# Routed experts in tiles of 200 slots, with the second product's weights standing and its result turned back

**Profile.** How to read it: one execution, slowest core, us unless ns; L and a number is a source line. 1 busy time by engine, 2 the same in 40 slices (tenths; PEclk the granted TensorE clock), 3 DMA queues, 4 the chain that set the end, 5 groups by cost and what they waited for, 6 DMA issues and landing times. The chain is left out here.

```text
span 679.5 us, 14214 instructions
## 1 busy us (share of the span) xinstructions
PE 617.1 (91%) x4611; PEld 488.2 (72%) x4612; DVE 387.4 (57%) x1087; ACT 315.3 (46%) x864; POOL 144.8 (21%) x159
## 2 busy tenths in 40 slices
PE   3888989997889899999999999989999997899897
PEld 1456666774745799999999896658888886535675
DVE  3477887887242222222222223758898875498666
ACT  1675666664221122222222223469999983465100
POOL 2252333302044460000000006620100020082000
PEclk9999999999699999999999999989999997899899
DMA  7172222024922159786955516876698810300000
GB/s 219 51 201 55 76 66 56 23 70 159 397 96 68 53 190 274 216 247 202 320 179 178 179 31 185 263 199 121 133 173 164 164 41 1 122 21 0 15 20 21
DMA packets 63628, 89.16 MB, mean 131 GB/s; under 512 B 18889, under 2 KB 56058, under 8 KB 63322
## 3 DMA queue, kind: packets, MB, share of 16 engines
q1 hardware_dynamic: 51576, 56.95, 30.7%
q10 hardware_dynamic: 8194, 20.79, 9.7%
q0 software_dynamic: 3808, 10.78, 5.7%
HBM read 67.49 MB, written 17.94 MB: 126 GB/s over the span
## 5 line engine op out<-in xcount | busy, mean ns | idle before, releaser
L1030 PEld LDWEIGHTS bank<-xgT,w 128*128 128x128 f32 x1008 | 115.3, 192 | 9.0 <-issue 8.3
L1030 PE MATMUL bank<-xgT,w 128*128 128x128 f32 x1008 | 116.6, 276 | 5.5 <-issue 5.4
L986 ACT ACTIVATE gel_e<-bank,b 128x128 f32<-128x128 f32 x126 | 39.5, 364 | 136.6 <-PE bank L1030 136.6
L1006 DVE SCALAR_TENSOR_TENSOR act_e<-bank,b,gel_e 128x128 f32<-128x128 f32 x126 | 38.4, 347 | 96.5 <-ACT gel_e L986 96.5
L1269 ACT ACTIVATE ys<-xn,least 112x375 f32<-112x375 f32 x128 | 76.6, 602 | 1.2 <-DVE least L1351 0.8
L1351 DVE CUSTOM_DVE_ANT_0 xn<-bank,bias 112x375 f32<-112x375 f32 x128 | 65.5, 545 | 13.1 <-PE bank L1478 11.7
L540 DVE TENSOR_TENSOR attn<-attn,keep 125x448 f32<-125x448 f32 x96 | 63.7, 724 | 11.3 <-ACT attn L510 11.0
L1485 PE MATMUL bank<-const,ys 112*125 112x112 f32 x384 | 62.6, 273 | 0.1
L1485 PEld LDWEIGHTS bank<-const,ys 112*125 112x125 f32 x384 | 60.8, 192 | 1.6 <-issue 0.6
L510 ACT ACTIVATE attn<-bank 125x448 f32<-125x448 f32 x96 | 45.2, 545 | 30.6 <-PE bank L638 30.4
L1038 PE MATMUL bank<-w,act_e 128*128 128x256 f32 x252 | 57.9, 379 | 0.0
(11 more groups left out here) (251 smaller groups left out, 1012.4 us busy)
## 6 DMA issues: line engine op xcount, KB each, us to landing
w<-in_L_ffn_We ACTq DMA_DIRECT2D x10, 1536.0 KB, 6.8
w<-in_L_ffn_We SPq DMA_DIRECT2D x12, 768.0 KB, 6.8
ks<-keys SPq DMA_DIRECT2D x24, 375.0 KB, 6.3
ctxT<-in_ctxT SPq DMA_DIRECT2D x16, 375.0 KB, 3.9
keys<-halves SPq DMA_DIRECT2D x8, 750.0 KB, 6.0
xg<-zeros SPq DMA_DIRECT2D x7, 512.0 KB, 10.3
qd<-queries SPq DMA_DIRECT2D x60, 56.0 KB, 7.3
w<-in_L_ffn_We SPq DMA_DIRECT2D x2, 1536.0 KB, 9.0
```

The source lines that it names most:

```text
L986: ins = act.activation(gel[:, c, i, :], m.bank[c][:, (2 + i) * SLOT:(3 + i) * SLOT], ACT.Gelu, bias=m.b1[:, u, HM + 2 * c + i:HM + 2 * c + ...
L1006: ins = dve.scalar_tensor_tensor(out=act_e[:, 2 * c + i, :], in0=m.bank[c][:, i * SLOT:(i + 1) * SLOT], scalar=m.b1[:, u, 2 * c + i:2 * c ...
L1030: mm = pe.matmul(m.bank[c][:, i * SLOT:(i + 1) * SLOT], m.w1[:, u, k, part * 128:(part + 1) * 128], m.xgT[:, k, :], start=k == 0, stop=k = ...
```

**Old kernel.**

| | kernel before |
|---|---|
| time, median of 3 runs | 682.03 us |
| the profiled execution's own time | 681.17 us |
| its span | 679.5 us |
| TensorE busy (matmul) | 617.1 us, 91% |
| TensorE busy (weight loads) | 488.2 us, 72% |
| VectorE busy | 387.4 us, 57% |
| ScalarE busy | 315.3 us, 46% |
| mean granted TensorE clock | 0.977 |
| first matmul of the expert phase starts | 231.03 us |
| last addition of b2 in the expert phase starts | 407.37 us |

**Task.**

```python
def _L0_ffn_ref(x, Ws1, bs1, Ws2, bs2, We1, be1, We2, be2, Wr, br):
    D, E, HS, HR, TAU = 256, 12, 2 * 256, 3 * 256, 1.5
    def _geglu(h):
        a, g = jnp.split(h, 2, axis=-1)
        return a * jax.nn.gelu(g, approximate=False)
    xf = x.reshape(-1, D)
    ys = _geglu(xf @ Ws1 + bs1) @ Ws2 + bs2
    logits = (xf @ Wr + br) / TAU
    top_val, top_idx = jax.lax.top_k(logits, 2)
    top_w = jax.nn.softmax(top_val, axis=-1)
    w = jnp.einsum('nke,nk->ne', jax.nn.one_hot(top_idx, E), top_w)
    h = jnp.einsum('nd,edh->enh', xf, We1) + be1[:, None, :]
    yE = jnp.einsum('enh,ehd->end', _geglu(h), We2) + be2[:, None, :]
    return ys + jnp.einsum('end,ne->nd', yE, w)
...
x = x + attention_0(layernorm(x), ctx)
x = x + tanh(g_ffn[0]) * _L0_ffn_ref(layernorm(x))
x = x + attention_1(layernorm(x), ctx)
x = x + tanh(g_ffn[1]) * gated(layernorm(x))
```

**Modification.** A tile has 200 slots, kept in two pieces of 100 rows wherever slots lie on partitions; `ET`, the largest number of tiles, falls from 26 to 20, and the zeroed buffer has 22 x 200 rows in place of 28 x 128. In each group the gate parts are formed ahead of the value parts, in banks and with signals of their own. The second product has w2 as its weights and streams the activations, so its result has features on the partitions; VectorE copies that to SBUF, TensorE turns it in four pieces, and VectorE adds b2 to the rows. The next tile's rows are turned after the second product, into another bank.

```diff
-SLOT = 128
+SLOT = 200
+PIECE = SLOT // 2
+TURN, YTURN = 6, 4
...
-        zeros = sb("zeros", [SLOT, ZR * D])
+        zeros = sb("zeros", [PIECE, ZR * D])
...
-                for c in range(XROWS // ZR):
+                for c in range(2 * XROWS // ZR):
...
 def turn_slots(pe, m, j):
...
     for k in range(KD):
-        mm = pe.transpose(m.bank[3][:, k * SLOT:(k + 1) * SLOT], m.xg[:, k * 128:(k + 1) * 128], m.ident)
+        for a in range(2):
+            mm = pe.transpose(m.bank[TURN][:, k * SLOT + a * PIECE:k * SLOT + (a + 1) * PIECE], m.xg[:, a, k * 128:(k + 1) * 128],
+                              m.ident[:PIECE, :PIECE])
...
                 def gelus(j, u):
                     for c in range(C):
-                        act.wait_ge(h_done, C * j + c + 1)
+                        act.wait_ge(g_done, C * j + c + 1)
...
                 def multiply(j, u):
                     for c in range(C):
                         dve.wait_ge(gelu_done, C * j + c + 1)
+                        dve.wait_ge(h_done, C * j + c + 1)
...
                     dve.wait_ge(y_done, j + 2)
+                    dve.tensor_copy(yT[:], m.bank[7][:, 0:KD * SLOT].rearrange("p (k n) -> p k n", k=KD)).then_inc(yT_copied, 1)
+                    dve.wait_ge(y_turned, j + 1)
                     dve.wait_ge(y_out, 16 * j + 16)
-                    dve.tensor_tensor(y[:], m.bank[4][:, 0:D], m.b2[:, u, :], ALU.add).then_inc(y_copied, 1)
+                    dve.tensor_tensor(y[:], m.bank[YTURN][:PIECE, 0:2 * D].rearrange("p (a n) -> p a n", a=2),
+                                      spread_over(m.b2[:PIECE, u, :], 1, 2), ALU.add).then_inc(y_copied, 1)
...
                     for c in range(C):
                         pe.wait_ge(act_done, C * j + c + 1)
-                        for i in range(4):
-                            part = (i // 2) * HM + 2 * c + i % 2
-                            for k in range(KD):
-                                mm = pe.matmul(m.bank[c][:, i * SLOT:(i + 1) * SLOT], m.w1[:, u, k, part * 128:(part + 1) * 128],
-                                               m.xgT[:, k, :], start=k == 0, stop=k == KD - 1)
-                        mm.then_inc(h_done, 1)
-                    turn_slots(pe, m, j + 1)
-                    pe.wait_ge(y_copied, j + 1)
+                        if c == C - 1:
+                            pe.wait_ge(y_copied, j + 1)
+                        for a, done in ((1, g_done), (0, h_done)):
+                            for i in range(2):
+                                part = a * HM + 2 * c + i
+                                for k in range(KD):
+                                    mm = pe.matmul(m.bank[2 * c + a][:, i * SLOT:(i + 1) * SLOT], m.w1[:, u, k, part * 128:(part + 1) * 128],
+                                                   m.xgT[:, k, :], start=k == 0, stop=k == KD - 1)
+                            mm.then_inc(done, 1)
                     for k in range(HM):
                         if k % 2 == 0:
                             pe.wait_ge(act_done, C * (j + 1) + k // 2 + 1)
-                        mm = pe.matmul(m.bank[4][:, 0:D], act_e[:, k, :], m.w2[:, u, k, :], start=k == 0, stop=k == HM - 1)
+                        for o in range(KD):
+                            mm = pe.matmul(m.bank[7][:, o * SLOT:(o + 1) * SLOT], m.w2[:, u, k, o * 128:(o + 1) * 128], act_e[:, k, :],
+                                           start=k == 0 and o == 0, stop=k == HM - 1 and o == KD - 1)
                     mm.then_inc(y_done, 1)
+                    turn_slots(pe, m, j + 1)
+                    pe.wait_ge(yT_copied, j + 1)
+                    for o in range(KD):
+                        for a in range(2):
+                            mm = pe.transpose(m.bank[YTURN][:PIECE, a * D + o * 128:a * D + (o + 1) * 128], yT[:, o, a * PIECE:(a + 1) * PIECE],
+                                              m.ident)
+                    mm.then_inc(y_turned, 1)
```

More of the change, by code:

```diff
@@ L217, in build @@
                     m.b1, m.b2 = sb("b1", [128, 2, 2 * HM], F32, ex), sb("b2", [128, 2, D], F32, ex)
-                    m.xg, m.xgT = sb("xg_rows", [128, D], F32, ex), sb("xgT", [128, KD, SLOT], F32, ex)
+                    m.xg, m.xgT = sb("xg_rows", [PIECE, 2, D], F32, ex), sb("xgT", [128, KD, SLOT], F32, ex)
                     route_phase(nc, d, m)
@@ L725, in _ @@
                 sp.wait_ge(zero_done, 1)
-                xz = xg_d[0:XROWS * SLOT, :].rearrange("(c p r) n -> c p (r n)", p=SLOT, r=ZR)
-                for c in range(XROWS // ZR):
+                xz = xg_d[0:XROWS * SLOT, :].rearrange("(c p r) n -> c p (r n)", p=PIECE, r=ZR)
+                for c in range(2 * XROWS // ZR):
                     sp.dma_start(xz[c], zeros[:]).then_inc(zero_out, 16)
@@ L740, in _ @@
                 pool.memset(zeros[:], 0.0).then_inc(zero_done, 1)
-                pool.wait_ge(zero_out, 16 * (XROWS // ZR))
+                pool.wait_ge(zero_out, 16 * (2 * XROWS // ZR))
                 pool.wait_ge(pos_done, 1)
@@ L883, in load_slots @@
     rows = m.xg_d[j * SLOT:(j + 1) * SLOT, :] if isinstance(j, int) else m.xg_d[bass.ds(j * SLOT, SLOT), :]
-    eng.dma_start(m.xg[:], rows).then_inc(m.rows_in, 16)
+    eng.dma_start(m.xg[:], rows.rearrange("(a p) n -> p a n", p=PIECE)).then_inc(m.rows_in, 16)
 def turn_slots(pe, m, j):
@@ L899, in copy_turned_slots @@
     act.wait_ge(m.turned, j + 1)
-    act.activation(m.xgT[:], m.bank[3][:, 0:KD * SLOT].rearrange("p (k n) -> p k n", k=KD), ACT.Copy).then_inc(m.turned_copied, 1)
+    act.activation(m.xgT[:], m.bank[TURN][:, 0:KD * SLOT].rearrange("p (k n) -> p k n", k=KD), ACT.Copy).then_inc(m.turned_copied, 1)
     load_slots(act, m, j + 1)
@@ L914, in expert_phase @@
         gel, act_e = sb("gel_e", [128, C, 2, SLOT]), sb("act_e", [128, HM, SLOT])
-        y, none = sb("y_rows", [128, D]), sb("no_rows", [128, D])
-        h_done, gelu_done, act_done, y_done, y_copied, y_out = (sem("e" + n) for n in
-            ("h_done", "gelu_done", "act_done", "y_done", "y_copied", "y_out"))
+        yT, y, none = sb("y_turned", [128, KD, SLOT]), sb("y_rows", [PIECE, 2, D]), sb("no_rows", [PIECE, 2 * D])
+        g_done, h_done, gelu_done, act_done, y_done, y_copied, y_out = (sem("e" + n) for n in
+            ("g_done", "h_done", "gelu_done", "act_done", "y_done", "y_copied", "y_out"))
+        yT_copied, y_turned = sem("eyT_copied"), sem("ey_turned")
         none_done, none_out = sem("none_done"), sem("none_out")
@@ L948, in store @@
                     hold(sp, y_copied, j + 2, m.passed)
-                    sp.dma_start(m.y_d[bass.ds(j * SLOT, SLOT), :], y[:]).then_inc(y_out, 16)
+                    sp.dma_start(m.y_d[bass.ds(j * SLOT, SLOT), :].rearrange("(a p) n -> p a n", p=PIECE), y[:]).then_inc(y_out, 16)
                 experts(sp, lambda i, u: None, store, lambda i, u: load_expert_rest(sp, d, m, 2 * i + u + 2, u))
@@ L967, in _ @@
                 with pool.Fori(end, ET + 1) as j:
-                    pool.dma_start(m.y_d[bass.ds(j * SLOT, SLOT), :], none[:]).then_inc(none_out, 16)
+                    pool.dma_start(m.y_d[bass.ds(j * SLOT, SLOT), :].rearrange("(p a) n -> p (a n)", p=PIECE), none[:]).then_inc(none_out, 16)
                 for b in range(2):
@@ L982, in gelus @@
                     for c in range(C):
-                        act.wait_ge(h_done, C * j + c + 1)
+                        act.wait_ge(g_done, C * j + c + 1)
                         act.wait_ge(act_done, C * j + c + 1)
                         for i in range(2):
-                            ins = act.activation(gel[:, c, i, :], m.bank[c][:, (2 + i) * SLOT:(3 + i) * SLOT], ACT.Gelu,
+                            ins = act.activation(gel[:, c, i, :], m.bank[2 * c + 1][:, i * SLOT:(i + 1) * SLOT], ACT.Gelu,
                                                  bias=m.b1[:, u, HM + 2 * c + i:HM + 2 * c + i + 1])
@@ L1003, in multiply @@
                         dve.wait_ge(gelu_done, C * j + c + 1)
+                        dve.wait_ge(h_done, C * j + c + 1)
                         dve.wait_ge(y_done, j + 1)
                         for i in range(2):
-                            ins = dve.scalar_tensor_tensor(out=act_e[:, 2 * c + i, :], in0=m.bank[c][:, i * SLOT:(i + 1) * SLOT],
+                            ins = dve.scalar_tensor_tensor(out=act_e[:, 2 * c + i, :], in0=m.bank[2 * c][:, i * SLOT:(i + 1) * SLOT],
                                                            scalar=m.b1[:, u, 2 * c + i:2 * c + i + 1], in1=gel[:, c, i, :],
```

**Predicted.** TensorE was taken to set the pace: 21 x 8.16 + 5.4 = 176.8 us before, 12 x 13.8 + 5.4 = 171.0 us after, plus 1 us for the last turn, a gain of about 5 us: 677.0 us, range 672 to 691.5.

**Effect.** Run time went up by 1.4%.

| | before | after |
|---|---|---|
| time, median of 4 runs each | 682.24 us | 693.23 us |
| ratio | | 1.014, 95% interval 1.0098 to 1.0182 |
| span of the profiled execution | 679.5 us | 691.5 us |
| first matmul of the expert phase | 231.03 us | 232.48 us |
| last addition of b2 starts | 407.37 us | 415.45 us |

The kernel became 1.4% slower. The ratio is taken over the fast runs (one of the four after, 705.88 us, was in the chip's slow state); the two medians alone give 1.016. Of the 12.0 us between the two spans, 1.45 us are there ahead of the expert phase, most of it in code that the change does not touch. The expert phase gives 6.6 us, the way from the last addition to the first gather 1.14 us (4.42 us in place of 3.28 us), and 2.8 us are spread over what follows.

What follows compares the result with a forecast made beforehand.

Steps and rivals of the forecast that it cites:

- thirteenth tile: Expert phase: strongest way to slower; one expert holding over 200 tokens adds a tile and makes the kernel about 691 us.
- the work: TensorE in the expert phase: twelve tiles of 200 slots at about 13.8 us each, if no expert holds over 200 tokens.
- the wait ahead of the turns back: End of each tile: TensorE may go on about 1.0 us after the second product, once VectorE's copy is done.
- 5.4 us of idle between pairs: TensorE between pairs of experts: 5.4 us of idle, counted alike in the sums for the kernel before and the changed one.
- the larger zero-filling lies beside other work: Zero-filling, larger with tiles of 200 slots: claimed to lie beside other work; no time added for it.
- the 1 us that the forecast set aside for the last turn: End of the expert phase: 1 us more for the last turn, on top of the 171.0 us for tiles and idle.
- gates ahead of values wins nothing: Forming gate parts ahead of value parts in the expert phase: no gain, since no wait on gelu shows.

**Why the prediction was wrong.**

The forecast was 677.0 us with a range to 691.5, and its strongest way to a loss was a thirteenth tile; the kernel took 693.2 us with twelve tiles.

**The main cause.** The turned second product ends each tile in a chain, VectorE's copy and four turns back, during which TensorE has nothing else queued. With the late-weights wait already removed by issuing the zero stores early, the kernel took 686.1 us; with the rows taken straight out of the second product as well, it took 670.6 us, 0.981 of the kernel before, and the expert phase fell from 179.1 to 164.2 us. Of these 15 us, 8.9 are idle that the profile calls "issue" (the engine waited for nothing that it shows) and 5.0 are three products at a lower clock; the work of a tile fell by only 0.11 us, 13.76 to 13.65. The second cause is a late weight load: the stores that zero unused output tiles grew from six of 128 KB to nine of 200 KB and ran beside the load of the third expert's w2, for which TensorE waited 5.35 us. Moving only these stores brought 693.2 to 686.1 us (each against the kernel before: 1.014 and 1.0044), of which the expert phase shows 3.8 us.

**Right: the work.** Twelve tiles of about 13.8 us were forecast; the trace has 12 x 13.76 us (8.22 first product, 4.06 second, 0.83 to the turns back, 0.65 for them) = 165.1 us. That the sum fits so well is in part luck: the wait ahead of the turns back was forecast at 1.0 us and the turns at 0.45, and the two errors of 0.2 us cancel. In the kernel before, 21 x 8.17 us = 171.5 us. The larger tiles do save TensorE some 6 us.

**Wrong: 5.4 us of idle between pairs, carried over as a constant.** Of the kernel before's 5.4 us, 2.7 lie ahead of the first matmul. Inside the phase "issue" grew from 2.7 to 7.6 us. Between the experts of a pair the kernel before shows next to none (0.15 us once), the new one 0.34 to 0.44 us, and at a pair 1.05 to 1.43 us in place of 0.3 to 0.6. The loop and the switch of experts were always there; before, they passed while queued matmuls of the second product ran. Now TensorE's stream stops at the wait for VectorE's copy, and only four short turns are left to cover them. When the turns worked on a constant and waited for nothing, the same loops and the same turns showed no idle, and the kernel took 663.2 us against 686.1 with the zero stores early alone. The Trainium skill ("TensorE: Matmul & The Clock Gate", section "Architectural detail: the array is 16× 32×32, not 1× 128×128") gives TensorE a queue 64 instructions deep; the traces agree as far as they show: behind 24 queued records, with the rows straight out or the turns waiting for nothing, whole switches are hidden, and behind the 12 of the kernel before all but 0.3 to 0.6 us at a pair.

**Wrong: no term for the clock.** It was reckoned at the level of the kernel before, 1.00 in the whole phase. Behind two of the pauses of 1.42 and 1.43 us the granted clock was 0.83 over the next product, which took 10.06 us in place of 8.38; behind the wait for the third expert's weights it was 0.85 and 9.82 us. Together 4.8 us. Both levels, 1.2 and 2.4 GHz, mix in such a stretch. A third pause of 1.43 us had no slow product behind it; with the zero stores early, three of four pauses of 1.37 to 1.48 us had one. So a pause of that length, next to a few small turns, brings the fall often, not always. The Trainium skill (the same page, section "Part 1: The HAM clock gate (the "warmup" mystery)") says that an idle array falls to 1.2 GHz and has to work before it returns. The rows agree on the fall and on the slow work behind it (10.06 us in place of 8.38); that pauses of 1.4 us suffice is shown by these runs, not by the page.

**Wrong: "the larger zero-filling lies beside other work".** For the rows zeroed before routing no cost shows (the phase starts 1.45 us later, and with the stores alone moved, the code ahead of it being the same, 4.3 us earlier than that). For the output tiles a cost does show. Expert three is reached after two tiles, not four, and at its start TensorE waits for w1 and w2. Its w1 came in time. Its w2 was issued at 248.79 us and wanted at 260.36, 11.6 us later, where the kernel before had 14.1 us (249.84 to 263.96). It landed 16.4 us after its issue, in the kernel before 12.7. With the stores moved ahead it landed in 11.2 us, so without them the shorter time just sufficed. And w2 is not needed before the second product: a wait for it behind the first product, which takes 8.2 us, should by these times have cost nothing (an estimate; it was not tried). The Trainium skill ("DMA: Bandwidth & Descriptors", section "Queues, rings and completion order") says that a DMA engine takes turns between queues with work; the runs agree, since w2 took 11.2 us in place of 16.4 and the wait vanished when the stores had gone out earlier.

Sum for the expert phase: 165.1 of work + 7.6 issue + 5.35 weights + 4.8 clock = 182.9 us, and 182.97 were measured from the first matmul to the last addition of b2. The three terms that the forecast lacked (4.9 more of issue, 5.35 and 4.8) are 15 of the 16.2 us by which it was too low. Of the other 5.4 us of the span's growth, 1.14 us is the longer way from that addition to the gather. It matches the 1 us that the forecast set aside for the last turn, but by luck: with no turn at all, the rows straight out and the stores early, that way took 4.50 us. 1.45 us lie ahead of the phase and 2.8 us behind the gather; between this kernel and the one with the stores alone moved, these stretches differ by 4.3 and 3.4 us with the same code, so no cause can be named for them.

**The feared thirteenth tile** did not come. And the remark that gates ahead of values wins nothing was not tried by itself.

**What to carry to other kernels.**

Idle time at a loop's end is not a constant: ask what queued work hides the loop's instructions, and whether the change puts a wait for another engine, followed by only a little work, in its place. When work per step shrinks or moves, redo the deadline of each prefetch, with everything that is on the DMA queues at that moment. When a wait covers several loads, find from their landing times which one ended it, and ask whether each could be waited for where it is first used (not tried here). Two hidden costs can mask each other: removing the serial end alone brought 8.5 us, removing the stores alone 7 us, both 23 us.

**What was not expected of the hardware.**

The same 48 records took 8.38 us behind one pause of 1.43 us and 10.06 us behind another of the same length. And a weight load of 1,536 KB, which landed a median of 6.8 us after its issue in the kernel before, landed a median of 9.5 us after it in the new one, and still 9.2 us with the zero stores early. So those stores are not the reason, and the cause stays open.
